# A decoder layer on one core: the last two head pairs taken by token halves, beside the first queries of the cross attention

## The diff under test

Before, the pairs 1 to 6 ran in the loop on each engine, the last pair followed in the mode "end", and a fifth mode "last" drained the pipeline. Now the loop ends after pair 5. The pairs 6 and 7 are written out as eight units in the order half 0 of pair 6, half 0 of pair 7, half 1 of pair 6, half 1 of pair 7. Pair 7 has weight buffers of its own (`home(it)` chooses them), so both pairs' weights are there at once. The query tiles lie in memory of their own instead of in memory that the self attention used before. VectorE makes only the statistics and the weighing of the queries; the products with cosine and sine and their sum are GpSimd's for all four parts. The queries of the first part are prepared on GpSimd ahead of the last unit's probabilities. On TensorE the query transposes of part 0 stand ahead of the projections of the last two halves, and the cross scores of tiles 0 and 1 ahead of the projection of the very last half.

```diff
+LOOPED = PAIRS - 2
+LAST = ((PAIRS - 2, 0), (PAIRS - 1, 0), (PAIRS - 2, 1), (PAIRS - 1, 1))
+SLOTS = PAIRS * CHUNKS
+ALL = 2 * SLOTS
...
+        xq_t = [sb(f"xq{i}", [P, 2, D]) for i in range(2)]
...
+        wqk_hi_b = [sbm(f"wqk_hi_b{h}", [P, KC, 2, HD], F32R) for h in range(2)]
...
+        def home(it):
+            return 1 if isinstance(it, int) and it == PAIRS - 1 else 0
...
 # GpSimd
+            def queries(d):
+                query_cosines(d)
+                query_sines(d)
+                rotate_queries(d)
...
+            for j in range(8):
+                n = LOOPED * 4 + j
+                if j == 0:
+                    lo_qk(1, PAIRS - 2)
+                    lo_v(PAIRS - 2)
+                if j == 1:
+                    lo_qk(0, PAIRS - 1)
+                if j == 2:
+                    lo_qk(1, PAIRS - 1)
+                    lo_v(PAIRS - 1)
+                if j == 3:
+                    lo_o(PAIRS - 2)
+                if j == 5:
+                    lo_o(PAIRS - 1)
+                rope_add(n, j % 2)
+                normalise(n - 1, (j - 1) % 2)
+            queries(0)
+            normalise(ALL - 1, 1)
+            query_factor(0)
+            queries(1)
+            query_factor(1)
...
 # ScalarE
+            for j in range(8):
...
+                if j == 1:
+                    hi_qk(0, PAIRS - 1)
+                    hi_qk(1, PAIRS - 1)
+                if j == 2:
+                    hi_v(PAIRS - 1)
...
+                unit(LOOPED * 4 + j, 2 * LOOPED + j // 2, j % 4, "loop")
+            copy_probsT(ALL - 2)
+            exponentials(ALL - 1, 1)
+            ao_high(ALL - 2, 1, 0)
 
             copy_qT(0)
+            copy_probsT(ALL - 1)
+            ao_high(ALL - 1, 1, 1)
...
 # TensorE
+            for j in range(8):
+                n, s = LOOPED * 4 + j, LOOPED * 2 + j // 2
+                it, c = LAST[j // 2]
+                project_qk(n, it, c, j % 2, "loop")
+                if j < 2:
+                    prepare(6 + j)
+                scores(n - 1, (j - 1) % 2)
+                transpose_probs(n - 2, j % 2)
+                if j % 2:
+                    project_v(s, it, c)
+                else:
+                    pe.wait_ge(v_copied, s)
+                    if j < 4:
+                        project_out(s - 2, LOOPED - 1, j // 2, j // 2)
+                    else:
+                        project_out(s - 2, *LAST[j // 2 - 2], j // 2 - 2)
+                attend(n - 2, s - 1, (s - 1) % 2, j % 2)
+            scores(ALL - 1, 1)
+            transpose_probs(ALL - 2, 0)
+            attend(ALL - 2, SLOTS - 1, 1, 0)
...
             queries(0)
-            project_out(PAIRS, 1)
+            pe.wait_ge(v_copied, SLOTS)
+            project_out(SLOTS - 2, *LAST[2], 0)
+            transpose_probs(ALL - 1, 1)
             pe.wait_ge(cons_done, 1)
             pe.wait_ge(kblk_loaded, 16 * XH)
-            pe.wait_ge(mask_done, 4 * PAIRS)
             cross_scores(0)
+            attend(ALL - 1, SLOTS - 1, 1, 1)
+            pe.wait_ge(mask_done, ALL)
             cross_scores(1)
-            queries(1)
+            pe.wait_ge(out_added, SLOTS - 1)
+            project_out(SLOTS - 1, *LAST[3], 1)
             for w in range(UNITS):
                 transpose_cross(w)
+                if w == 0:
+                    queries(1)
...
 # VectorE
+            for j in range(8):
+                n, s = LOOPED * 4 + j, LOOPED * 2 + j // 2
+                rope(n, 0)
+                if j < 2:
+                    copy_prepared(6 + j)
+                mask_and_max(n - 1, (j - 1) % 2)
+                if j == 7:
+                    query_stats(0)
+                rope(n, 1)
+                if j == 7:
+                    query_weigh(0)
+                reciprocals(n - 1, (j - 1) % 2)
+                if j % 2 == 0:
+                    add_out(s - 2, (0, 1, 0, 0)[j // 2])
+                ao_low(n - 2, (s - 1) % 2, j % 2)
+            mask_and_max(ALL - 1, 1)
+            query_stats(1)
+            query_weigh(1)
+            reciprocals(ALL - 1, 1)
+            ao_low(ALL - 2, 1, 0)
+            add_out(SLOTS - 2, 1)
...
             for v in range(UNITS):
                 cross_max(v)
                 cross_shift(v)
-                if v in (1, 2):
-                    query_part(1 + v, 0)
-                    query_part(1 + v, 1)
+                if v == 0:
+                    ao_low(ALL - 1, 1, 1)
+                if v == 2:
+                    add_out(SLOTS - 1, 1)
+                if v in (3, 4):
+                    query_stats(v - 1)
+                    query_weigh(v - 1)
```

More of the change, by code:

```diff
@@ L131, in decoder_kernel @@
         br_bc = sb("br_bc", [P, E])
+        xq_t = [sb(f"xq{i}", [P, 2, D]) for i in range(2)]
+        xcos_t = [sb(f"xcos{i}", [P, 2, D]) for i in range(2)]
+        qT = sb("qT", [P, TILES, KC, P])
         main_mem = ExitStack()
@@ L147, in decoder_kernel @@
         wo_lo = sbm("wo_lo", [P, 2, D], F32R)
+        wqk_hi_b = [sbm(f"wqk_hi_b{h}", [P, KC, 2, HD], F32R) for h in range(2)]
+        wqk_lo_b = [sbm(f"wqk_lo_b{h}", [P, KC, 2, HD], F32R) for h in range(2)]
+        wv_hi_b = sbm("wv_hi_b", [P, KC, 2 * HD], F32R)
+        wv_lo_b = sbm("wv_lo_b", [P, KC, 2 * HD], F32R)
+        wo_hi_b = sbm("wo_hi_b", [P, 2, D], F32R)
+        wo_lo_b = sbm("wo_lo_b", [P, 2, D], F32R)
         swapped = [sbm(f"swapped{i}", [P, CN]) for i in range(2)]
@@ L172, in decoder_kernel @@
         main_mem.close()
[L175 to L178, removed]
         fhm_lo = [sb(f"fhm_lo{c}", [P, EM, CN], F32R) for c in range(2)]
@@ L336, in has @@
         def has(mode, u, lag):
[L338 to L342, removed]
+            return mode != "first" or u - lag >= 0
+        def home(it):
+            return 1 if isinstance(it, int) and it == PAIRS - 1 else 0
         def prep_groups():
@@ new lines, in query_sines @@
+            def query_sines(d):
+                q4 = xq(d).rearrange("p t (h f d) -> p (t h) f d", f=2, d=XD // 2)
+                o4 = xsin(d).rearrange("p t (h f d) -> p (t h) f d", f=2, d=XD // 2)
+                sn = C("xsinq").rearrange("p (f d) -> p f d", f=2)
+                for f in range(2):
+                    i = pool.tensor_tensor(o4[:, :, f, :], q4[:, :, 1 - f, :],
+                                           sn[:, f, :].unsqueeze(1).to_broadcast([P, 2 * XH, XD // 2]), ALU.mult)
+                i.then_inc(xq_sin, 1)
@@ L487, in iteration, with rotate_queries @@
+            def rotate_queries(d):
+                pool.wait_ge(xq_cos, d + 1)
+                pool.wait_ge(xq_sin, d + 1)
+                pool.tensor_tensor(xq(d), xcos(d), xsin(d), ALU.add).then_inc(xq_done, 1)
+            def queries(d):
+                query_cosines(d)
+                query_sines(d)
+                rotate_queries(d)
             def iteration(it, mode):
                 for u in range(4):
[L489 to L497, removed]
+                    if u == 0:
+                        lo_qk(1, it)
+                        lo_v(it)
+                    if u == 3:
+                        lo_o(it)
+                        lo_qk(0, it + 1)
+                    rope_add(it * 4 + u, u % 2)
@@ L505, in _ @@
             iteration(0, "first")
-            with pool.Fori(1, PAIRS - 1) as it:
+            with pool.Fori(1, LOOPED) as it:
                 iteration(it, "loop")
-            iteration(PAIRS - 1, "end")
-            iteration(PAIRS, "last")
+            for j in range(8):
[19 more added lines that the diff above has]
+            query_factor(1)
             def expert_rstd(d):
@@ L645, in copy_probsT, with copy_v @@
                 i.then_inc(probsT_done, 1)
[L647 to L655, removed]
-                act.wait_ge(av_done, n + 1)
-                act.activation(ao_hi[c][h][:, :], BAV[:, :], ACT.Copy).then_inc(ao_hi_done, 1)
+            def copy_v(s, side):
+                act.wait_ge(v_done, s + 1)
+                if needed(s - 1) and needed(s):
+                    act.wait_ge(av_done, 2 * s - 2)
+                act.activation(vals[side][:, 0:2, :], BW0[:, :].rearrange("p (t n) -> p t n", t=2), ACT.Copy)
+                act.activation(vals[side][:, 2:4, :], BW1[:, :].rearrange("p (t n) -> p t n", t=2), ACT.Copy).then_inc(v_copied, 1)
@@ new lines, in ao_high, with unit @@
+            def ao_high(n, side, h):
+                act.wait_ge(av_done, n + 1)
+                act.activation(ao_hi[side][h][:, :], BAV[:, :], ACT.Copy).then_inc(ao_hi_done, 1)
+            def unit(n, s, u, mode):
+                swap(n)
+                if has(mode, u, 2):
+                    copy_probsT(n - 2)
+                if has(mode, u, 1):
+                    exponentials(n - 1, (u - 1) % 2)
+                if u % 2:
+                    copy_v(s, u // 2)
+                if has(mode, u, 2):
+                    ao_high(n - 2, ((u - 2) % 4) // 2, u % 2)
@@ L659, in iteration @@
             def iteration(it, mode):
                 for u in range(4):
```

(97 more changed lines are left out.)

200 lines of the change are left out of this document (62 added, 138 removed).

## The computation

```python
# x (16, 64, 256); self attention: 16 heads of 128, causal, RoPE; cross attention: 16 heads of 16 on 4 key/value heads
x = x + attn(layernorm(x), w_qkv, w_out)
x = x + xattn(layernorm(x), ctx, ctx, q_norm_w, k_norm_w, wx_out)
x = x + ffn(layernorm(x), A, B, Wr, br)      # 8 experts of rank 64, the best one for each token

def attn(x, w_qkv, w_out):
    q, k, v = heads(x @ w_qkv)
    q, k = q * cos + rotate_half(q) * sin, k * cos + rotate_half(k) * sin
    p = softmax(causal(q @ k.T / sqrt(128)))
    return (p @ v) @ w_out                   # every head adds to every token

def xattn(q, k, v, ...):
    q = rms_norm(q, q_norm_w); q = q * cos + rotate_half(q) * sin   # likewise k
    return softmax(causal(q @ k.T / 4)) @ v @ wx_out.T
```

## Where the time went without the edit

| | before |
|---|---|
| median of 3 runs | 357.82 us |
| the profiled execution | 358.32 us, span 356.5 us |
| mean granted TensorE clock | 0.976 |
| TensorE busy | 328.2 us (92%) |
| VectorE busy | 247.1 us (69%) |
| ScalarE busy | 246.4 us (69%) |
| GpSimd busy | 180.3 us (51%) |
| chain that ended last | TensorE 74%, VectorE 16%, ScalarE 5% |

### Profiler output for the unedited kernel

How to read it: one execution, slowest core, us unless ns; L and a number is a source line. 1 busy time by engine, 2 the same in 40 slices (tenths; PEclk the granted TensorE clock), 3 DMA queues, 4 the chain that set the end, 5 groups by cost and what they waited for, 6 DMA issues and landing times.

```text
span 356.5 us, 7966 instructions
## 1 busy us (share of the span) xinstructions
PE 328.2 (92%) x2798; PEld 281.4 (79%) x2798; DVE 247.1 (69%) x506; ACT 246.4 (69%) x627; POOL 180.3 (51%) x167
## 2 busy tenths in 40 slices
PE   0888999999999999999999999999868599998996
PEld 0666878999888998889988899888855377776985
DVE  4999976766648666476764766666589969857644
ACT  1566798897797887889779788877732476637440
POOL 5747874675475477367547546744313923222100
PEclk9999999999999999999999999999989699999699
DMA  7780120011002002001201201028000000000002
GB/s 218 168 222 3 30 87 5 21 36 61 0 29 88 0 29 88 0 5 34 79 0 29 88 0 31 1 23 93 7 0 2 0 2 3 3 2 0 2 29 88
DMA packets 22051, 14.33 MB, mean 40 GB/s; under 512 B 10632, under 2 KB 22032, under 8 KB 22032
## 3 DMA queue, kind: packets, MB, share of 16 engines
q1 hardware_dynamic: 22032, 14.08, 15.4%
HBM read 11.98 MB, written 1.05 MB: 37 GB/s over the span
## 4 chain that ended last, share of the span: by engine, by line
PE 74%; DVE 16%; ACT 5%; issue 2%; DMA 1%; SPq 0%; ACTq 0%; DVEq 0%
PE banks L798 21%; PE banks L847 11%; PE banks L863 11%; PE banks L832 7%; PE banks L811 5%; PE banks L821 3%; PE banks L1063 2%; PE banks L986 2%; PE banks L1029 2%; PE banks L970 2%; DVE xn L1140 2%; PE banks L1002 2%; DVE fhm_lo L1424 2%; PE banks L953 1%; DMA xr<-in_x 1%
## 5 line engine op out<-in xcount | busy, mean ns | idle before, releaser
L476 POOL TENSOR_TENSOR qk<-cos_t,sin_t 128x512 f32<-128x512 f32 x64 | 82.4, 1287 | 81.9 <-DVE sin_t L1203 81.9
L1201 DVE TENSOR_TENSOR cos_t<-banks,cst 128x512 f32<-128x512 f32 x64 | 43.9, 686 | 36.9 <-ACT swapped L625 36.8
L633 ACT ACTIVATE expd<-masked,nmax 128x64 f32<-128x64 f32 x128 | 43.1, 337 | 13.3 <-DVE nmax L1214 12.9
L624 ACT ACTIVATE swapped<-banks 64x512 f32<-64x512 f32 x64 | 38.1, 595 | 16.4 <-PE banks L798 15.6
L1203 DVE TENSOR_TENSOR sin_t<-swapped,cst 128x512 f32<-128x512 f32 x64 | 47.8, 747 | 0.0
L798 PE MATMUL banks<-xT_hi,wqk_hi 128*128 128x512 f32 x128 | 43.5, 422 | 0.9 <-ACT xT_hi L601 0.7
L1234 DVE TENSOR_TENSOR ao_lo<-banks,ao_hi 128x512 fp32r<-128x512 f32 x32 | 22.1, 691 | 27.4 <-ACT ao_hi L657 27.4
L798 PE MATMUL banks<-xT_lo,wqk_hi 128*128 128x512 f32 x128 | 40.5, 398 | 0.0
L798 PE MATMUL banks<-xT_hi,wqk_lo 128*128 128x512 f32 x128 | 40.1, 395 | 0.0
L832 PE MATMUL banks<-probsT,vals 128*128 128x128 f32 x256 | 35.0, 281 | 3.9 <-ACT probsT L644 2.2
L625 ACT ACTIVATE swapped<-banks 64x512 f32<-64x512 f32 x64 | 37.8, 590 | 0.7
(11 more groups left out here) (153 smaller groups left out, 746.5 us busy)
## 6 DMA issues: line engine op xcount, KB each, us to landing
w_st<-in_L_attn_w_qkv SPq DMA_DIRECT2D x24, 256.0 KB, 3.4
wo_st<-in_L_attn_w_out SPq DMA_DIRECT2D x8, 256.0 KB, 2.8
xr<-in_x SPq DMA_DIRECT2D x4, 256.0 KB, 4.0
kblk<-kT SPq DMA_DIRECT2D x16, 64.0 KB, 3.3
out<-xn SPq DMA_DIRECT2D x8, 128.0 KB, 1.7
cx<-in_ctx SPq DMA_DIRECT2D x3, 256.0 KB, 6.4
xn<-in_L_ffn_A SPq DMA_DIRECT2D x1, 512.0 KB, 4.0
xn<-in_L_ffn_B SPq DMA_DIRECT2D x2, 256.0 KB, 5.1
```

The source lines that it names most:

```text
L476: pool.tensor_tensor(qk[h][i][:, :], cos_t[i][:, :], sin_t[i][:, :], ALU.add).then_inc(qk_roped[i], 1)
L624: act.activation(swapped[i][0:S, :], bk[S:P, :], ACT.Copy)
L633: i = act.activation(expd[h][:, t, :], masked[h][:, t, :], ACT.Exp, bias=nmax[h][:, t:t + 1], scale=1.0, accum_out=rsum[h][:, t:t + 1])
L1201: dve.tensor_tensor(cos_t[i][:, :].rearrange("p (b n) -> p b n", n=S), bk[:, :].rearrange("p (b n) -> p b n", n=S), cos.unsqueeze(1).to_br ...
```

## Measured

New time over old: 0.9866, so faster.

| | before | after |
|---|---|---|
| median, 20 runs each on one chip | 359.62 us (357.5 to 362.24) | 355.13 us (352.89 to 358.69) |
| ratio of the runs | 1 | 0.9866, 95% interval 0.984 to 0.9893 |
| the profiled execution | 358.32 us | 357.68 us |
| its span | 356.5 us | 355.8 us |
| mean granted clock in it | 0.976 | 0.976 |

The kernel became 1.34% faster, 4.8 us of 359.6 us by the ratio. Four of the 20 runs after, of 358.5 to 358.7 us, count as a slower state and stand outside the ratio (with them it is 0.989); the medians hold all 20 runs and lie 4.5 us apart. A second trace of the unchanged new kernel, taken with the experiments, has a span of 353.1 us and a clock of 0.981.

What follows compares the result with a forecast made beforehand. TensorE was taken as the bound until the drain, where it idles 6.9 us. After about 3 us of new waits, the gain was 5.3 us, the middle of 2.9 and 7.6, giving 352.5 us, range 349.3 to 356.0.

Steps and rivals of the forecast that it cites:

- filled drain: Last attention chain, TensorE idle 6.9 us: the first token half's query transposes and cross scores fill its waits.
- The relief of VectorE: Four query products and one sum, 686 ns each and more on VectorE, move to GpSimd, some 4.0 us there.
- The charge of 3 us for new waits: GpSimd's query chain: 1.2 us for statistics ahead of the last key rotation, 1.8 us at the query transposes.
- the start of the cross transposes: Behind output projections ending near 270.1 us: the first cross transpose, at 273.00 us before, comes 2.9 us earlier.
- the middle of 2.9 and 7.6 us: Gain taken as 5.3 us, between 2.9 us at the first cross transpose and 7.6 us at the sixth.
- what is won at the sixth is kept behind it: Behind the sixth cross transpose, forecast near 281.6 us instead of 289.25 us: TensorE limits again and keeps the gain.
- The reserve named for the rest: Cross units: VectorE's two late query parts may give some back, so 5.3 us was taken.
- The other side: GpSimd's chain and double weight work bring 5 to 6 us more waits than charged, giving 360 us; chance of slower 0.05.
- the small gain of 2.9 us: Lower end of the forecast gain: the first cross transpose 2.9 us earlier than 273.00 us.
- the double weight work of the eighth pair: Double weight work in one unit holds a rotation; part of the 5 to 6 us of extra waits.

## Looking back

### Why the prediction was right, and where its sum was off

The forecast was 352.5 us from a kernel of 357.82 us, 5.3 us faster. Measured in 20 runs each it was 359.62 us before and 355.13 us after, a ratio of 0.9866, which is 4.8 us of the 359.62 us (the medians differ by 4.5 us). Direction and cause held, and the size came out close. Of the 2.6 us between the forecast time and the measured one 1.8 us are the kernel before, whose median in 20 runs was that much above the one in 3 runs. The new kernel has two traces: the first with a span of 355.8 us, the second with 353.1 us.

**The main cause is the filled drain.** Since the first token half has all its heads one stage earlier, its cross scores are worked by TensorE and VectorE ahead of the very last projection instead of behind it. (The query transposes of its first part stood ahead of that projection before, too.) With only this order of scores and projection taken back on TensorE and VectorE, and the token halves, the second weight buffers and the products on GpSimd kept, the kernel took 360.25 us, 1.0013 of the kernel before (0.9975 to 1.005), while the unchanged new kernel took 355.02 us on the same chip. VectorE's first cross maximum was at 270.77 us in the kernel before, is at 266.22 us in the new one, and went to 275.39 us with the order taken back. So the 5.2 us between these two medians are the whole gain, within the noise: the rest of the change brings nothing measurable by itself, it makes the filling possible and costs waits of its own, which the filling has to win back.

**The relief of VectorE was counted as a part of the change, and is not what pays.** The prediction listed four products and one sum moved to GpSimd, 3.6 us in the trace before, and charged waits for them. Done alone in the old kernel this move gave 360.6 us, a ratio of 1.0033 (0.9997 to 1.007), and the first cross transpose came 2.4 us later: the query transposes waited 1.37 us for GpSimd. Whether the new kernel would be better with these products on VectorE was not tried.

**The charge of 3 us for new waits was about right in size.** The sum was 1.2 us for the statistics ahead of the last key rotation and 1.8 us at the query transposes. In the traces TensorE waits 1.16 us for the last rotated keys, and at the query transposes 1.54 us where the products ahead of them ran at full clock and 0.61 us where they ran at half of it. These two places, the only ones that were charged, make 2.7 and 1.8 us; a wait of 0.38 us between them was not charged, and one of 0.86 us had stood in the kernel before as well.

**The step that failed is the start of the cross transposes, because the sum kept full clock.** The prediction laid out the rows at full-clock durations and had the output projections end near 270.1 us, with the first cross transpose, at 273.00 us before, 2.9 us earlier. The traces have that transpose at 271.64 and 272.55 us, 1.4 and 0.5 us earlier. During the waits just named the granted clock fell to half, that is from 2.4 to 1.2 GHz: two products of the projection of the last but one half, right behind them, took 0.43 us from start to start, and two of the last projection 0.24 us. This made the former projection 4.3 us long in one trace and 5.1 us in the other, against 2.9 us for the last one, so 1.4 to 2.2 us were lost to the clock and not to any wait. Taken off the two measured starts, by an estimate from these rows, they leave 270.2 and 270.4 us, where the forecast was. The prediction had a granted clock of 0.79 among its rows for this part of the kernel before, and put nothing on it. With that projection put ahead of the probabilities, where it fills the first of the waits, the clock stayed at 1.00 from 254 to 270 us, where all four traces of the other order have 0.76 or 0.79, the first cross transpose came at 268.81 us and the kernel took 353.13 us (4 runs; its interval of 0.9792 to 0.9883 overlaps the new kernel's). The Trainium skill, in "TensorE: Matmul & The Clock Gate", section "Why this matters for your kernels", warns of idle gaps between bursts of matmuls as a cause of drops in throughput in mid-kernel. The drop here agrees with it in its cause, but the page speaks of one long gap, and here there are four short ones, of 0.38 to 1.54 us; for these the traces decide.

**That 5.3 us came so near to 4.8 us is in part luck.** It was the middle of 2.9 and 7.6 us, for a term that wasn't worked out, and neither end was met. The 2.9 us at the first cross transpose became 1.4 and 0.5 us, as said. The sixth was laid at 281.6 us, 7.6 us earlier than before; it came at 285.02 us (4.2 us earlier) in the second trace, and at 288.74 us (0.5 us earlier) in the first. That what is won at the sixth is kept behind it held within 1 us: from there to the end it was 67.3 us before, and 68.1 and 67.1 us after. The reserve named for the rest, VectorE's two late query parts, is a part of it. In both traces VectorE makes the statistics and the weighing of query part 3 ahead of the first cross normalising (here the second trace):

```profile
278.68 0.43 DVE L1326 TENSOR_SCALAR fvar<-bn 128x2 f32<-128x2 f32 x1
279.03 1.88 DVE L1332 SCALAR_TENSOR_TENSOR xq<-xr,bn,qw_bc 128x256 f32<-128x256 f32 x2
280.83 0.24 DVE L1396 RECIPROCAL xrec<-banks 128x16 f32<-128x16 f32 x1
281.11 0.42 DVE L1400 TENSOR_TENSOR xao<-banks,xrec 128x256 f32<-128x256 f32 x1
```

TensorE waited 2.93 us for the last of these lines. With the late parts put behind the normalising that wait went, but 2.2 us came back ahead of two later groups of transposes, and the sixth cross transpose came only 0.9 us earlier, 0.4 us of which were there already at the first, ahead of the edited place. So the late parts hold TensorE wherever they stand in this order, and moving them is worth some 0.5 us.

**The other side did not happen.** The prediction's way to a slower kernel was that GpSimd's query chain and the weight work of the eighth pair together bring 5 to 6 us more waits than charged, which was said to give 360 us. (Added to the forecast of 352.5 us they give 358 us; 360 us comes out only from the small gain of 2.9 us. The range, too, reaches down to 349.3 us, 8.5 us of gain, for which the sum has no term.) GpSimd held the query transposes, but for 0.61 to 1.54 us, and the last probabilities not at all. From 25 to 254 us TensorE was busy for 226.4 us, and for 227.1 us before, and the products with the values around 252 us began no later (252.22 and 252.33 us, and 253.03 us before), so the double weight work of the eighth pair held nothing that counts.

**The traces of one kernel differ by the clock.** With the same program the span was 355.8 us where the clock from 280 to 290 us was 0.66, and 353.1 us where it was 1.00, behind the same wait of 2.9 us. The runs of the new kernel with a mean clock of 0.99 took 352.9 to 353.6 us, and two with 0.976 took 357.4 and 357.7 us. What decides it from one execution to the next is not known. So one trace of each kernel would have shown a gain of 0.7 us for a change that brings 4.8 us.

### What to carry to other kernels

At a seam between two stages, look for a part of the data that is ready first, and put its work of the next stage into the waits of the last one; the value lies in the order at the seam, and the buffers that make it possible bring nothing by themselves. When laying out such a stretch from rows, look at the granted clock that the rows show there, and charge the work behind the waits at it; and try to put the longest block of independent matmuls into the first wait, not behind it, which here kept the clock up. A change of this kind is judged by many timed runs: one trace of each kernel can miss it.

### What the hardware showed beside that

VectorE's weighing reads two tensors, `xr` and `qw_bc`, from SBUF. Two of these instructions take 0.87 us with GpSimd idle. With GpSimd in a tensor operation of its own they took far longer. Timeline of the second trace of the new kernel, GpSimd and VectorE:

```profile
252.94 1.44 POOL L491 TENSOR_TENSOR qk<-cos_t,sin_t 128x512 f32<-128x512 f32 x1 [1.84 <-DVE sin_t L1255]
254.83 0.61 POOL L498 TENSOR_TENSOR probs<-expd,rrec 128x256 f32<-128x256 f32 x1 [0.45 <-DVE rrec L1271]
255.40 1.27 POOL L508 TENSOR_TENSOR xcos<-xq,cst 128x512 f32<-128x512 f32 x1
256.62 1.40 POOL L516 TENSOR_TENSOR xn<-xq,cst 128x256 f32<-128x256 f32 x2
258.17 1.26 POOL L524 TENSOR_TENSOR xq<-xcos,xn 128x512 f32<-128x512 f32 x1
...
252.78 1.89 DVE L1332 SCALAR_TENSOR_TENSOR xq<-xr,bn,qw_bc 128x256 f32<-128x256 f32 x2
...
257.28 2.42 DVE L1332 SCALAR_TENSOR_TENSOR xq<-xr,bn,qw_bc 128x256 f32<-128x256 f32 x2
...
275.51 0.88 DVE L1332 SCALAR_TENSOR_TENSOR xq<-xr,bn,qw_bc 128x256 f32<-128x256 f32 x2
```

The pair at 252.78 us ended at 254.67 us, behind GpSimd's addition (to 254.38 us), and the pair at 257.28 us at 259.70 us, behind GpSimd's sum (to 259.43 us). They lost 1.0 and 1.5 us. The first loss lies on the chain that the query transposes wait for: the reciprocal of the last but one unit stood behind that pair, GpSimd waited 0.45 us for it, and its query products to 259.43 us follow from there without a gap. The reciprocal that the last probabilities need stood behind the second pair, which held nobody, since TensorE took these probabilities only at 264.56 us. It isn't new with this change: in the kernel before such a pair took 1.88 us at 278.08 us, beside GpSimd's products and sum. The Trainium skill, in "SBUF — State Buffer", section "SBUF: two separate sides", says that a VectorE instruction with two SBUF inputs and a GpSimd instruction that reads SBUF exclude each other for the whole of an instruction. The ends of these rows agree with that. With the late query parts behind the normalising, though, a pair at 280.02 us took 0.88 us while GpSimd made a product of only 128x2 (280.04 to 280.74 us), so not every product of GpSimd costs it that much. No run here was made to test the lock. So moving work from VectorE to GpSimd can cost VectorE a part of what it was to save.
